# Turning tiles 6 to 8 beside the preceding tile, and the last image's copies in GpSimd's queue

## The chip, the core and the metric

One core of one Trainium2 chip runs the kernel. The time is that of the device in microseconds (us) for one execution, as the median of several; a second figure is the span of one profiled execution, from its first to its last instruction. TensorE (PE), VectorE (DVE), ScalarE (ACT) and GpSimd (POOL) compute; SyncE (SP) only issues transfers, and GpSimd issues some as well. All transfers run on the core's 16 DMA engines, SP's through the queue q1 and GpSimd's through q0.

## What is computed

The input is eight images of 128 channels and 96 x 96 pixels. Each is normalised by groups (32 groups of 4 channels), and cut into 576 patches of 4 x 4 pixels. A small router scores the patches; the 144 best of each image go through an expert (three convolutions), are weighted by their score, and are added to the image at their place.

```python
patches = ...                                   # (b, 576, c, 4, 4) of the normalised image
scores = sigmoid(logits).reshape(b, 576)
top_vals, top_idx = top_k(scores, 144)
sel = take_along_axis(patches, top_idx)         # (b * 144, c, 4, 4)
y = pixel_unshuffle(sel, 2)
y = silu(bn(conv2d(y, ew1)))                    # 512 -> 64 channels, 1x1
y = silu(bn(conv2d(y, dww, groups=64, pad=1)))  # depthwise 3x3
y = bn(conv2d(y, ew2))                          # 64 -> 512 channels
refined = pixel_shuffle(y, 2) * top_vals
out = x + scattered(refined, top_idx)
```

## The kernel before

The output is written twice. First every patch row of 8 KB is copied from `in_patches` to `out_x` unchanged, DRAM to DRAM, in three chunks of 192 rows (1.57 MB) for each image: `copy_chunk`, line 217, all issued by SP. Then the selected rows are overwritten. The 8 x 144 selected patches make nine tiles of 128 (`TILES`), so a tile straddles two images. Tile m is gathered by GpSimd (`gather`, line 252) from `in_patches` into one of five buffers `sel[m % 5]`, goes through the expert, is added to itself there by `refine` on VectorE (line 495), and is scattered by GpSimd to `out_x` (`scatter`, line 259). A scatter waits for both refines of its tile and for all copies of images m-1 and m, since it overwrites rows that the copies write; a gather of tile 5 or later waits for the scatter that frees its buffer, m-5.

Every engine runs a loop over steps t, written out by hand, and semaphores tie the engines together. Image t is averaged and routed in step t; its ranking and the search for the indices of its patches follow one step later (`RANKED`); tile t-3 goes through the expert in step t (`EXPERT`). From t = 8 on there are no more images and only tiles 5 to 8 are left, the tail. On SP the order is: six loads of image 0, the weights, loads of images 1 and 2, then the loads of later images as buffers come free with copies between them, and behind the last load all copies that are left, in order of image; at the end SP waits for all copies and scatters. On GpSimd step 8 (r = 7) is: gather 7, gather 8, scatter 4; the steps after it are scatters 5, 6, 7 and 8.

For a tile TensorE does, in order: `turn` (line 618, 16 transposes of `sel` in two halves j into the PSUM tile `pairs`), `conv1` (line 629, 16 matmuls into `hid`), `depthwise` (line 641) and `conv2` (line 649, both halves, again into `pairs`). Between them ScalarE reads: `normalise_turned` (line 338) after each half of the turn, giving `sel_t`; `hidden1` after conv1, `hidden2` after depthwise. Since turn and conv2 of every tile use the same two halves of `pairs`, the turn of tile m waits, half by half, for the refine of tile m-1. The PSUM tile `misc` holds the router's results of an image up to its scores; after the scores of the last image nothing uses it. `find` (line 608) is the matmul that turns the ranking of image r into the indices that gather r reads; in step 8 `find(7)` stands first on TensorE, ahead of the turn of tile 5.

Of the kernel before, what the change touches and what calls it, by code (L numbers as in the profile page):

```python
# [37 lines left out]
SELS = 5  # L38
DVE_PIECES, POOL_PIECES = (1, 2, 3), (4, 5)
# [22 lines left out]
def build(nc, x, patches, small_pack, wide_pack, out):  # L62
    ctx = ExitStack()
    with ctx:  # L64
# [140 lines left out]

        def span_of(n):
            return min(2 * TILE, (TOPK * n) % TILE + TOPK) if n < B - 1 else 2 * TILE

        block = ctx.enter_context(nc.Block())

        @block.sync
        def _(sp):
            def load_chunk(n, q):
                sp.dma_start(X[n % SLOTS][:, q * CH_PIX:(q + 1) * CH_PIX],  # L214
                             x[n, :, q * CH_PIX:(q + 1) * CH_PIX]).then_inc(load[n][q], 16)

            def copy_chunk(n, q):
                r = slice(n * NP + q * CH_ROWS, n * NP + (q + 1) * CH_ROWS)
                sp.dma_start(out[r, :].rearrange("(b a) w -> a b w", b=2),  # L219
                             patches[r, :].rearrange("(b a) w -> a b w", b=2)).then_inc(copied[n][q], 16)  # L220

            for p in range(PIECES):
                sp.dma_start(X[0][:, p * PC_PIX:(p + 1) * PC_PIX],
                             x[0, :, p * PC_PIX:(p + 1) * PC_PIX]).then_inc(first[p], 16)
            sp.dma_start(small[:, :], small_pack).then_inc(small_in, 16)
            sp.dma_start(wide, wide_pack).then_inc(wide_in, 16)
            for n in (1, 2):
                for q in range(CHUNKS):
                    load_chunk(n, q)
            copies = iter([(n, q) for n in range(B) for q in range(CHUNKS)])  # L230
            copy_chunk(*next(copies))
            for n in range(3, B):
                image_free(sp, n - SLOTS)
                for q in range(CHUNKS):
                    load_chunk(n, q)
                    if q != 1:
                        copy_chunk(*next(copies))
            for n, q in copies:
                copy_chunk(n, q)
            for n in range(B):  # L240
                for q in range(CHUNKS):
                    sp.wait_ge(copied[n][q], 16)
            for m in range(TILES):
                sp.wait_ge(scattered[m], 16)

        @block.gpsimd
        def _(pool):
# [48 lines left out]
            for t in range(B + EXPERT + 2):  # L296
# [10 lines left out]
                if r == B - 1:  # L307
                    gather(B)
                if 0 <= m:
                    scatter(m)  # L310

        @block.scalar
        def _(act):
# [24 lines left out]
            def normalise_turned(m, j):  # L338
                act.wait_ge(turned_ps, 2 * m + j + 1)
                cut = min(TILE, (TOPK * m) % TILE if m < B else TILE)  # L340
                for n, part in ((m - 1, slice(0, cut)), (m, slice(cut, TILE))):
                    if part.start < part.stop:
                        done = nc.scalar.activation(  # L343
                            sel_t[:, :, :, j, part].rearrange("c r i s -> c i r s"),
                            pairs[:, j, :, :].rearrange("c i (r s) -> c i r s", r=4)[:, :, :, part],
# [20 lines left out]
            for t in range(B + EXPERT + 1):  # L366
# [5 lines left out]
                if 0 <= m:  # L372
                    normalise_turned(m, 0)
                    normalise_turned(m, 1)
# [11 lines left out]
                if a == B - 1:  # L386
                    scores(a)
                if 0 <= m:
                    hidden2(m)
                if a < B - 1:  # L390
                    scores(a)
# [182 lines left out]
        def _(pe):  # L574
# [43 lines left out]
            def turn(m, j):  # L618
                if j == 0:
                    pe.wait_ge(gathered[m], 16)  # L620
                if m:
                    pe.wait_ge(refined, 2 * m - 1 + j)
                v = sel[m % SELS][:, :].rearrange("s (i j r c) -> s i j r c", i=2, j=2, r=4)
                for i in range(2):
                    for r in range(4):
                        done = nc.tensor.transpose(pairs[:, j, i, TILE * r:TILE * r + TILE], v[:, i, j, r, :], s_at("ident"))  # L626
# [22 lines left out]
            def conv2(m, j):  # L649
                pe.wait_ge(h2_ready, m + 1)  # L650
                pe.wait_ge(turned_read, 2 * m + j + 1)
                for i in range(2):
# [8 lines left out]
            for t in range(B + EXPERT + 1):  # L661
                a, r, m = t, t - RANKED, t - EXPERT
                if r == B - 1:
                    find(r)
                if 0 <= m:
# [3 lines left out]
                if 0 <= m:  # L669
                    turn(m, 1)  # L670
                if a < B:
# [11 lines left out]
                if a == B - 1:  # L683
                    own_scores(a)
                if 0 <= m:
                    depthwise(m)
                    conv2(m, 0)
# [63 lines left out]
```

## Time and profile before

| | |
|---|---|
| median of 3 runs | 246.89 us (246.54 to 247.34) |
| the profiled execution's own time | 246.62 us |
| its span | 244.8 us |
| mean granted TensorE clock | 0.81 |
| moved by DMA | 95.98 MB, mean 392 GB/s |
| busy: TensorE, VectorE, ScalarE, GpSimd | 153.1, 145.1, 148.3, 81.2 us |

The page gives the busy time of each engine, the span in 40 equal slices, the DMA queues, the chain of waits that ended last and the costliest groups of instructions. The timeline lists instructions in order of time, merged where equal ones follow each other, with the idle time before them and what ended it. The view of stretches gives busy time by engine, the granted clock of TensorE and the DMA share for any part of the span. A granted clock of 1.00 is 2.4 GHz, one of 0.50 is 1.2 GHz.

### The profile page before, as it was taken

To read this page: it belongs to the slowest core of one execution; us is meant where nothing else is said; L and a number is where in the kernel's file an instruction comes from. 1 tells how busy PE (TensorE), PEld (TensorE's weight loads), DVE (VectorE), ACT (ScalarE), POOL (GpSimd) and SP (SyncE) were. 2 spreads that over 40 slices of the span, in tenths; PEclk is the share of its full clock that TensorE was granted. 3 is DMA by queue.
4 is the path that set the end of the run, shared out by engine and by line. 5 is a ranking of instruction groups with operands and counts; after the bars stand their busy time and mean duration, and the time that the engine had idled before them with its cause. 6 is when DMAs were issued, how large, how long until landed. Compare 5 with 4: busy or idle time off the path is not lost.

```text
span 244.8 us, 2465 instructions
## 1 busy us (share of the span) xinstructions
PE 153.1 (63%) x780; PEld 101.0 (41%) x780; DVE 145.1 (59%) x339; ACT 148.3 (61%) x195; POOL 81.2 (33%) x94
## 2 busy tenths in 40 slices
PE   0000323723864887698588669884979957667750
PEld 0000112612652555463446365653575934434430
DVE  3984788799768549857894688339358004041230
ACT  2780899987946995979896669645340243241310
POOL 0032291761851391168109510951040131001011
PEclk9999999999999955575977556655665599999996
DMA  6999999999999999999999999999999999999936
GB/s 254 423 431 424 432 428 405 404 419 424 432 418 425 423 420 430 422 426 431 424 402 425 429 416 408 357 345 339 403 356 345 396 403 400 406 411 344 395 133 278
DMA packets 11772, 95.98 MB, mean 392 GB/s; under 512 B 1136, under 2 KB 1136, under 8 KB 2160
## 3 DMA queue, kind: packets, MB, share of 16 engines
q1 hardware_dynamic: 9168, 76.96, 78.2%
q0 software_dynamic: 2592, 18.88, 18.9%
q8 instruction: 6, 0.10, 0.2%
q14 instruction: 6, 0.05, 0.1%
HBM read 86.39 MB, written 47.19 MB: 546 GB/s over the span
## 4 chain that ended last, share of the span: by engine, by line
DMA 51%; SPq 38%; issue 4%; ACT 2%; DVE 2%; POOLq 1%; POOL 0%
SPq L219 32%; DMA x<-in_x 32%; DMA out_x<-in_patches 19%; SPq L214 6%; ACT junk L319 2%; DVE pooled L401 1%; POOLq L64 0%; POOL out_x L265 0%; DVE first_sum L410 0%; DVE neg_first L412 0%; POOLq L264 0%
## 5 line engine op out<-in xcount | busy, mean ns | idle before, releaser
L319 ACT ACTIVATE junk<-x,neg_first 128x1536 uint8<-128x1536 f32 x48 | 75.1, 1567 | 18.3 <-DVE neg_first L412 9.7
L401 DVE TENSOR_REDUCE pooled<-x 128x96 f32<-128x1536 f32 x34 | 58.3, 1741 | 17.3 <-DMA x<-in_x 17.0
L495 DVE SCALAR_TENSOR_TENSOR sel<-pairs,coef,sel 128x1024 f32<-128x1024 f32 x18 | 22.5, 1278 | 39.8 <-PE pairs L657 39.8
L343 ACT ACTIVATE sel_t<-pairs,shift,rstd 128x1024 f32<-128x1024 f32 (+7 forms) x32 | 24.6, 828 | 35.0 <-PE pairs L626 35.0
L287 POOL TENSOR_TENSOR sum<-x 128x768 f32<-128x768 f32 x14 | 25.4, 1811 | 36.7 <-issue 29.1
L626 PE MATMUL pairs<-small,sel 128*128 128x128 f32 x144 | 28.3, 363 | 6.6 <-DVE sel L495 6.5
L454 DVE SCALAR_TENSOR_TENSOR beaten<-score,small,order 128x576 uint8<-128x576 f32 (+1 forms) x40 | 31.7, 814 | 0.3
L626 PEld LDWEIGHTS pairs<-small,sel 128*128 128x128 f32 x144 | 23.6, 193 | 15.9 <-issue 13.0
L636 PE MATMUL hid<-sel_t,small 128*64 128x256 f32 x144 | 25.6, 518 | 6.3 <-ACT sel_t L343 6.3
L657 PE MATMUL pairs<-w,h 64*128 64x512 f32 x72 | 27.2, 847 | 0.0
L614 PEld LDWEIGHTS finds<-small,onehot 128*128 128x128 f32 (+13 forms) x160 | 20.9, 203 | 5.6 <-issue 5.2
L614 PE MATMUL finds<-small,onehot 128*128 128x2 f32 (+13 forms) x160 | 22.0, 259 | 0.0
L587 PE MATMUL misc<-pooled,rw_img 128*64 128x288 f32 x32 | 9.3, 678 | 20.2 <-DVE rw_img L436 20.2
L265 POOL DMA_INDIRECT out_x<-sel,index x9 | 9.4, 1049 | 36.5 <-DMA out_x<-in_patches 28.2
L250 POOL TENSOR_TENSOR rstd<-var_eps,minus_half 128x1 f32<-128x1 f32 x8 | 8.0, 1002 | 40.6 <-DVE var_eps L431 40.6
L636 PEld LDWEIGHTS hid<-sel_t,small 128*64 128x64 f32 x144 | 12.7, 182 | 14.9 <-ACT sel_t L343 7.4
L577 PE MATMUL misc<-sums,small 128*128 128x1 f32 x16 | 3.9, 311 | 22.6 <-DVE sums L509 17.2
L256 POOL DMA_INDIRECT sel<-in_patches,index x9 | 9.1, 1010 | 26.0 <-issue 21.2
L654 PE MATMUL pairs<-b,ones 64*128 64x512 f32 x36 | 13.8, 761 | 5.9 <-ACT h L356 5.9
L289 POOL TENSOR_TENSOR sum<-sum 128x384 f32<-128x384 f32 x14 | 14.0, 1001 | 1.1
L645 PE MATMUL hid<-h,taps 128*128 128x128 f32 x72 | 12.4, 325 | 2.7 <-ACT h L351 2.7
L356 ACT ACTIVATE h<-hid,small,bn 128x256 f32<-128x256 f32 x9 | 5.1, 564 | 14.0 <-PE hid L645 14.0
(68 smaller groups left out, 182.2 us busy)
## 6 DMA issues: line engine op xcount, KB each, us to landing
out_x<-in_patches SPq DMA_DIRECT2D x24, 1536.0 KB, 45.7
x<-in_x SPq DMA_DIRECT2D x21, 1536.0 KB, 39.1
x<-in_x SPq DMA_DIRECT2D x6, 768.0 KB, 7.9
sel<-in_wide SPq DMA_DIRECT2D x1, 768.0 KB, 13.6
small<-in_small SPq DMA_DIRECT2D x1, 656.0 KB, 12.2
sel<-in_patches,index POOLq DMA_INDIRECT x9, 11.4
out_x<-sel,index POOLq DMA_INDIRECT x9, 14.4
```

Source lines behind the costliest of these rows:

```text
L214: sp.dma_start(X[n % SLOTS][:, q * CH_PIX:(q + 1) * CH_PIX], x[n, :, q * CH_PIX:(q + 1) * CH_PIX]).then_inc(load[n][q], 16)
L219: sp.dma_start(out[r, :].rearrange("(b a) w -> a b w", b=2), patches[r, :].rearrange("(b a) w -> a b w", b=2)).then_inc(copied[n][q], 16)
L287: nc.gpsimd.tensor_tensor(s4, v[:, :, 0:2, :], v[:, :, 2:4, :], ALU.add).then_inc(pool_step, 1)
L319: nc.scalar.activation(junk[:, p % 2, :], X[n % SLOTS][:, p * PC_PIX:(p + 1) * PC_PIX], ACT.Square, bias=neg_first[:, n % 2:n % 2 + 1], ac ...
L343: done = nc.scalar.activation(sel_t[:, :, :, j, part].rearrange("c r i s -> c i r s"), pairs[:, j, :, :].rearrange("c i (r s) -> c i r s", ...
L401: nc.vector.tensor_reduce(pooled[:, n % 2, p * PC_P:(p + 1) * PC_P].rearrange("c (g w) -> c g w", w=GH), X[n % SLOTS][:, p * PC_PIX:(p + 1 ...
L454: done = nc.vector.scalar_tensor_tensor(out=beaten[0:p, g, :], in0=score[0:p, n % 2, :], scalar=ids[0:p, n, g, 1:2], in1=order[0:p, at:at ...
L495: nc.vector.scalar_tensor_tensor(out=v, in0=pairs[:, j], scalar=coef[:, m:m + 1], in1=v, op0=ALU.mult, op1=ALU.add).then_inc(refined, 1)
L614: done = nc.tensor.matmul(FOUND[m][0:width], onehot[0:p, g, TILE * m:TILE * m + width], ids[0:p, n, g, :], start=g == 0, stop=g == NRB - 1)
L626: done = nc.tensor.transpose(pairs[:, j, i, TILE * r:TILE * r + TILE], v[:, i, j, r, :], s_at("ident"))
L636: done = nc.tensor.matmul(hid[HID * i:HID * i + HID, 0, :], w1[:, r * HID:(r + 1) * HID], sel_t[:, r, i, :, :].rearrange("c j s -> c (j s) ...
L657: done = nc.tensor.matmul(pairs[:, j, i, :], h2[half, j, :], w2[half, :], start=False, stop=True)
```

## The change

The turn of tiles 6, 7 and 8 (`TAIL` = 6) writes to `misc` instead of `pairs`, both halves into the same two banks one after the other, so that it no longer waits for the refine of the tile before but for the scores of the last image and for ScalarE's reading of the half before. It moves into the step of the preceding tile: on TensorE the first half stands between conv1 and depthwise of tile m, the second between depthwise and conv2; on ScalarE the first normalisation stands ahead of hidden2 of tile m, the second behind it. conv2 of these tiles gets a wait for the refine of the tile before, since `pairs` has no other guard any more. In step 8 `find(7)` moves behind the turn of tile 5. Of the copies, the three chunks of image 7 leave SP's list; GpSimd issues them between gather 8 and scatter 4.

```diff
--- before.py
+++ after.py
@@ -36,6 +36,7 @@
 TILE = 128
 TILES = B * TOPK // TILE
 SELS = 5
+TAIL = 6
 DVE_PIECES, POOL_PIECES = (1, 2, 3), (4, 5)
 RANKED, EXPERT = 1, 3
 
@@ -203,8 +204,16 @@
             eng.wait_ge(square_done, (n + 1) * PIECES)
             pooled_by(eng, n)
 
+        def turned(m, j):
+            return pairs[:, j] if m < TAIL else misc
+
         def span_of(n):
             return min(2 * TILE, (TOPK * n) % TILE + TOPK) if n < B - 1 else 2 * TILE
+
+        def copy_chunk(eng, n, q):
+            r = slice(n * NP + q * CH_ROWS, n * NP + (q + 1) * CH_ROWS)
+            eng.dma_start(out[r, :].rearrange("(b a) w -> a b w", b=2),
+                          patches[r, :].rearrange("(b a) w -> a b w", b=2)).then_inc(copied[n][q], 16)
 
         block = ctx.enter_context(nc.Block())
 
@@ -213,11 +222,6 @@
             def load_chunk(n, q):
                 sp.dma_start(X[n % SLOTS][:, q * CH_PIX:(q + 1) * CH_PIX],
                              x[n, :, q * CH_PIX:(q + 1) * CH_PIX]).then_inc(load[n][q], 16)
-
-            def copy_chunk(n, q):
-                r = slice(n * NP + q * CH_ROWS, n * NP + (q + 1) * CH_ROWS)
-                sp.dma_start(out[r, :].rearrange("(b a) w -> a b w", b=2),
-                             patches[r, :].rearrange("(b a) w -> a b w", b=2)).then_inc(copied[n][q], 16)
 
             for p in range(PIECES):
                 sp.dma_start(X[0][:, p * PC_PIX:(p + 1) * PC_PIX],
@@ -227,16 +231,16 @@
             for n in (1, 2):
                 for q in range(CHUNKS):
                     load_chunk(n, q)
-            copies = iter([(n, q) for n in range(B) for q in range(CHUNKS)])
-            copy_chunk(*next(copies))
+            copies = iter([(n, q) for n in range(B - 1) for q in range(CHUNKS)])
+            copy_chunk(sp, *next(copies))
             for n in range(3, B):
                 image_free(sp, n - SLOTS)
                 for q in range(CHUNKS):
                     load_chunk(n, q)
                     if q != 1:
-                        copy_chunk(*next(copies))
+                        copy_chunk(sp, *next(copies))
             for n, q in copies:
-                copy_chunk(n, q)
+                copy_chunk(sp, n, q)
             for n in range(B):
                 for q in range(CHUNKS):
                     sp.wait_ge(copied[n][q], 16)
@@ -306,6 +310,8 @@
                     gather(r)
                 if r == B - 1:
                     gather(B)
+                    for q in range(CHUNKS):
+                        copy_chunk(pool, B - 1, q)
                 if 0 <= m:
                     scatter(m)
 
@@ -342,7 +348,7 @@
                     if part.start < part.stop:
                         done = nc.scalar.activation(
                             sel_t[:, :, :, j, part].rearrange("c r i s -> c i r s"),
-                            pairs[:, j, :, :].rearrange("c i (r s) -> c i r s", r=4)[:, :, :, part],
+                            turned(m, j)[:, :, :].rearrange("c i (r s) -> c i r s", r=4)[:, :, :, part],
                             ACT.Identity, scale=rstd[:, n:n + 1], bias=shift[:, n:n + 1])
                 done.then_inc(turned_read, 1)
 
@@ -369,7 +375,7 @@
                     channel_sums(a)
                 if n < B:
                     square(n, 0)
-                if 0 <= m:
+                if 0 <= m < TAIL:
                     normalise_turned(m, 0)
                     normalise_turned(m, 1)
                 if n < B:
@@ -385,8 +391,12 @@
                     square(n, 4)
                 if a == B - 1:
                     scores(a)
+                if TAIL - 1 <= m < B:
+                    normalise_turned(m + 1, 0)
                 if 0 <= m:
                     hidden2(m)
+                if TAIL - 1 <= m < B:
+                    normalise_turned(m + 1, 1)
                 if a < B - 1:
                     scores(a)
                 if n < B:
@@ -618,12 +628,15 @@
             def turn(m, j):
                 if j == 0:
                     pe.wait_ge(gathered[m], 16)
-                if m:
+                if m >= TAIL:
+                    pe.wait_ge(score_ready, B)
+                    pe.wait_ge(turned_read, 2 * m + j)
+                elif m:
                     pe.wait_ge(refined, 2 * m - 1 + j)
                 v = sel[m % SELS][:, :].rearrange("s (i j r c) -> s i j r c", i=2, j=2, r=4)
                 for i in range(2):
                     for r in range(4):
-                        done = nc.tensor.transpose(pairs[:, j, i, TILE * r:TILE * r + TILE], v[:, i, j, r, :], s_at("ident"))
+                        done = nc.tensor.transpose(turned(m, j)[:, i, TILE * r:TILE * r + TILE], v[:, i, j, r, :], s_at("ident"))
                 done.then_inc(turned_ps, 1)
 
             def conv1(m):
@@ -649,6 +662,8 @@
             def conv2(m, j):
                 pe.wait_ge(h2_ready, m + 1)
                 pe.wait_ge(turned_read, 2 * m + j + 1)
+                if m >= TAIL:
+                    pe.wait_ge(refined, 2 * m - 1 + j)
                 for i in range(2):
                     half = slice(HID * i, HID * i + HID)
                     nc.tensor.matmul(pairs[:, j, i, :], ones[half, :], b2[half, :], start=True, stop=False)
@@ -660,14 +675,14 @@
             pe.wait_ge(small_in, 16)
             for t in range(B + EXPERT + 1):
                 a, r, m = t, t - RANKED, t - EXPERT
-                if r == B - 1:
-                    find(r)
-                if 0 <= m:
+                if 0 <= m < TAIL:
                     turn(m, 0)
                 if a < B:
                     mean(a)
-                if 0 <= m:
+                if 0 <= m < TAIL:
                     turn(m, 1)
+                if r == B - 1:
+                    find(r)
                 if a < B:
                     variance(a)
                     router(a)
@@ -682,8 +697,13 @@
                     find(r)
                 if a == B - 1:
                     own_scores(a)
+                if TAIL - 1 <= m < B:
+                    turn(m + 1, 0)
                 if 0 <= m:
                     depthwise(m)
+                if TAIL - 1 <= m < B:
+                    turn(m + 1, 1)
+                if 0 <= m:
                     conv2(m, 0)
                 if a < B - 1:
                     own_scores(a)
```

## Rows read from the trace of the kernel before

**Rows 1.** Page, busy time by engine and the slices: TensorE, DMA share in tenths.

```profile
PE 153.1 (63%) x780; PEld 101.0 (41%) x780; DVE 145.1 (59%) x339; ACT 148.3 (61%) x195; POOL 81.2 (33%) x94
DMA  6999999999999999999999999999999999999936
```

**Rows 2.** Chain of waits, its last long piece: start us, us, what.

```profile
188.66 46.80 DMA out_x<-in_patches
```

**Rows 3.** Timeline of GpSimd from 193 us: start us, us, operation, idle before.

```profile
193.36 0.96 POOL L256 DMA_INDIRECT sel<-in_patches,index  x1 [10.24 <-issue]
199.11 0.94 POOL L256 DMA_INDIRECT sel<-in_patches,index  x1 [4.79 <-DMA out_x<-sel,index]
...
236.25 0.96 POOL L265 DMA_INDIRECT out_x<-sel,index  x1 [13.30 <-DMA out_x<-in_patches]
239.23 0.96 POOL L265 DMA_INDIRECT out_x<-sel,index  x1 [2.02 <-DVE sel L495]
```

**Rows 4.** Stretches: length, busy by engine, granted TensorE clock, DMA share, GB/s.

```profile
164.00:172.00 8.00, 3.86 (x18) 2.93 (x17) 6.71 (x24) 4.18 (x5) 1.07 (x1) 0.50 0.98 333
...
198.00:218.00 20.00, 14.76 (x102) 9.19 (x98) 4.95 (x4) 6.00 (x9) 2.92 (x3) 1.00 1.00 410
...
233.00:237.50 4.50, 3.60 (x20) 2.02 (x20) 1.02 (x1) 0.76 (x2) 0.96 (x1) 1.00 0.14 60
237.50:244.80 7.30, 0.02 (x2) 0.00 (x0) 1.45 (x2) 0.00 (x0) 0.96 (x1) 0.69 0.70 287
200.00:244.80 44.80, 26.76 (x176) 16.40 (x176) 9.90 (x8) 11.88 (x18) 4.93 (x6) 0.95 0.86 342
```

**Rows 5.** Timeline, 190 to 245 us: tile 6, turn of 7, refines of 8.

```profile
208.67 1.95 PE L636 MATMUL hid<-sel_t,small 128*64 128x256 f32 x16 [1.75 <-ACT sel_t L343]
...
213.10 0.50 PE L654 MATMUL pairs<-b,ones 64*128 64x512 f32 x2 [0.66 <-ACT h L356]
...
214.51 2.48 DVE L495 SCALAR_TENSOR_TENSOR sel<-pairs,coef,sel 128x1024 f32<-128x1024 f32 x2 [8.73 <-PE pairs L657]
214.53 1.02 PE L657 MATMUL pairs<-w,h 64*128 64x512 f32 x4
...
215.94 2.19 PE L626 MATMUL pairs<-small,sel 128*128 128x128 f32 x16 [0.39 <-DVE sel L495]
...
217.04 2.79 ACT L343 ACTIVATE sel_t<-pairs,shift,rstd 128x896 f32<-128x896 f32 x4 [3.99 <-PE pairs L626]
...
219.88 1.95 PE L636 MATMUL hid<-sel_t,small 128*64 128x256 f32 x16 [1.75 <-ACT sel_t L343]
...
236.48 2.48 DVE L495 SCALAR_TENSOR_TENSOR sel<-pairs,coef,sel 128x1024 f32<-128x1024 f32 x2 [8.29 <-PE pairs L657]
```

**Rows 6.** Timeline, 150 to 196 us: finds, conv1, a refine, the turn of 5.

```profile
152.28 2.39 PE L614 MATMUL finds<-small,onehot 128*128 128x2 f32 x20
...
172.64 3.32 PE L636 MATMUL hid<-sel_t,small 128*64 128x256 f32 x16
...
187.62 4.69 PE L614 MATMUL finds<-small,onehot 128*128 128x2 f32 x20
187.74 1.28 DVE L495 SCALAR_TENSOR_TENSOR sel<-pairs,coef,sel 128x1024 f32<-128x1024 f32 x1 [0.25 <-PE pairs L657]
...
192.25 3.67 PE L626 MATMUL pairs<-small,sel 128*128 128x128 f32 x16
```

**Rows 7.** Page, DMA issues: the gathers, count, median us from issue to landing.

```profile
sel<-in_patches,index POOLq DMA_INDIRECT x9, 11.4
```

**Rows 8.** DMA queues, 200 to 234 us: packets, MB, share (q1 SP's, q0 GpSimd's).

```profile
q1 hardware_dynamic: 1116, 8.41, 64.5%
q0 software_dynamic: 657, 4.73, 33.8%
```

**Rows 9.** DMA queues, 198 to 218 us, SP's queue.

```profile
q1 hardware_dynamic: 559, 4.24, 52.0%
```

**Rows 10.** DMA queues, 178 to 184 us, in which only SP's queue moved data.

```profile
q1 hardware_dynamic: 277, 2.09, 100.6%
```

## The prediction

> **What bounds the kernel now.** I read the page's slices first. The DMA engines are at 9 tenths in nearly every slice up to the last three, and only there does the digit fall [rows 1]. No compute engine is above two thirds of the span, so the transfers are the resource, and the end of the kernel is the only place where they are not used. The chain of waits says what opens that hole: its last long piece is the wait for the last copy of in_patches to out, which lands at 188.66 + 46.80 = 235.46 us [rows 2]. Only then may GpSimd issue the scatter of tile 7 (236.25), because its rows overlap images 6 and 7; the scatter of tile 8 follows at 239.23 and ended its own wait on VectorE's refine, not on a copy [rows 3]. The view by stretches prices the hole: between 233 and 237.5 us the engines are 0.14 busy, that is 4.5 x 0.86 = 3.9 us of nothing, while in the stretch after it the two scatters run alone [rows 4].
>
> So two things end within four us of each other: the copies (235.46) and tile 8's arithmetic (its second refine ends at 236.48 + 2.48 = 238.96 [rows 5]). Whichever of the two is moved alone uncovers the other. The change moves both.
>
> **Part 1, the turning.** In the tail each tile is a serial loop. From the start of conv1 of tile 6 (208.67) to that of tile 7 (219.88) is 11.21 us [rows 5]: conv1 1.95, then hidden1, depthwise and hidden2 (2.48 us, from 210.62 to 213.10), conv2 (213.10 to 215.55, 2.45 us), then the 16 transposes of the next tile (2.19) and ScalarE's two normalisations (2.79), and only then the next conv1. Afterwards the transposes of tile m+1 go to misc, which nothing uses after the last scores, and stand between conv1 and depthwise and between depthwise and conv2. What is left in series per tile, from the end of one conv1 to the end of the next: 8 transposes 1.10 (half of 2.19), one normalisation 1.40 (half of 2.79) and about 0.05 of handover, 8 transposes 1.10, conv2 2.45, conv1 1.95: 8.05 us. Hidden1 and depthwise lie beside the first turn and the normalisation; hidden2 is queued on ScalarE behind that normalisation and lies beside the second turn; the second normalisation lies beside conv2. If that cover were gone each tile would pay up to the 2.48. The gain is 11.21 - 8.05 = 3.2 us for each of three tiles. The added waits cost nothing: misc is free since the last scores, ahead of find(7); the turns into it wait for normalisations that are in the sum; and conv2's new wait for the refine of the tile before is met some 5 us ahead.
>
> The price is in front of it. find(7) now stands behind turn(5) on TensorE instead of ahead of it. Before, find ran from 187.62 for 4.69 us and the turn from 192.25 for 3.67, both at the lower clock [rows 6]. Now the turn runs from 187.7 to 191.4 (its second half needs tile 4's second refine, which ends at 187.74 + 1.28 = 189.0 [rows 6], before the first half is through), and find ends at 196.1 if it still takes 4.69, or 193.8 if the clock has risen and it takes the 2.39 of another find [rows 6]. Behind find are queued index, gather 7 and conv1 of tile 5. Gather 7 was issued 1.05 us after find's end [rows 3, 6], so it goes out at 194.9 to 197.2 and with the median 11.4 us of the page [rows 7] it lands at 206.3 to 208.6. Gather 8 still waits for scatter 3 (issue 199.11 [rows 3], landing 210.5). I take the late end: conv1 of tile 5 ends at 196.1 + 1.95 = 198.1, that of tile 6 at 206.2, then the turn of tile 7 waits 2.4 us for its gather (depthwise of tile 6 stands behind it, and scatter 6 behind that, which has other waits anyway); conv1 of tile 7 ends at 216.6, that of tile 8 at 224.7, and the rest of tile 8 takes what tile 6 takes now from the end of conv1 (210.62) to that of its refines (214.51 + 2.48), 6.4 us. Refine of tile 8 ends at about 231, with the fast find at 228.7: 8 to 10 us earlier than now. This alone is worth little, as the copies would still land at 235.46 and scatter 7 is already issued right after that; scatter 8 could follow sooner, but its issue ends at 240.2 now, about when scatter 7's 1.05 MB are through (237.2 + 2.6 at 410 GB/s), so that some tenths are to be had.
>
> **Part 2, the copies of image 7.** Three copies of 1.57 MB leave SP's queue. GpSimd issues them behind gather 8, at about 200 to 204 us at the 0.95 us of its own indirect DMAs (half as many rows again, so 0.95 to 1.5 each; no row shows a direct copy from GpSimd). Scatters 4 to 8 stand behind them in GpSimd's queue. Scatter 4 will land some 15 us later than now, and nobody but SP's last wait asks for it: gathers 7 and 8 need scatters 2 and 3. SP itself, with its issue gone, just waits.
>
> The DMA time is now summed from 200 us, when gather 8 is out. From there to the end the kernel moves 342 GB/s x 44.8 us = 15.3 MB [rows 4]; by queue, up to 234 us, 8.41 MB of copies and 4.73 MB of gathers and scatters, and after it scatters 7 and 8 with 2.10 [rows 8]. The same bytes are left after the change, in another order, and the rate depends on what runs with what:
> - gather or scatter beside copies: 410 GB/s over 198 to 218 us, SP's queue holding 52.0% of the engines' time, an even share [rows 4, 9];
> - copies alone: 2.09 MB over 178 to 184 us, all on SP's queue, 348 GB/s [rows 10];
> - scatters alone: the last stretch moves its 2.1 MB with a share of 0.70 in 7.3 us [rows 4], so 2.1 in 5.1 busy us, 410 in mid-stream.
>
> Step 1: gathers 7 and 8 beside SP's copies, 2.1 + 2.1 MB at 410: 10.2 us. Gather 7 starts later than now, by which SP's queue is some 0.45 MB further on at 200. Step 2: what is left of the copies, 8.47 (8.41 and the 0.06 missing to 15.3) - 0.45 - 2.1 = 5.9 MB, 1.2 from SP (the rest of image 6) and 4.7 from GpSimd (image 7), with nothing else beside it as scatters 4 and 5 wait in line: at 348, 17.0 us. Step 3: scatters 4, 5, 6 with 3.15 MB at 410, 7.7 us, and scatters 7 and 8 with all that follows to the span's end as now, 7.3 us. Together 42.2 us, so the span ends at 242.2. Against 244.8 that is -2.6 us.
>
> For this the queue must never run dry. Image 7's copies have their data by about 227.2, and with the 2.5 us that now pass between the fall of the DMA share (233 [rows 4]) and the landing (235.46), scatter 7 can be issued at about 230.5 and scatter 8 some 1.3 us behind it; scatters 4 to 6 keep the engines busy until 234.9. With even shares SP's 1.2 MB are through at about 217, so the copies of image 6 land well before that. Tile 8's refine (231) meets it with 4 us in hand.
>
> **Where both sides of an unknown lie.** Two copy streams side by side exist nowhere in the trace. Their rate lies between 333 GB/s (the slowest 8 us row, 164 to 172 [rows 4]) and the mixed 410: step 2 then takes 17.7 or 14.4 us. I take 348, the row with copies only, since the traffic is the same and only the queue differs. Scatters alone could be no faster than 348 either: step 3 grows by 1.4 us. GpSimd's issue, 3 to 5 us, is hidden behind the gathers' data.
>
> The Trainium skill (DMA: Bandwidth & Descriptors, Issuing engines are not separate DMA queues) states that DMAs started from different engines run on the same 16 DMA engines and interleave, so that spreading them brings no bandwidth. By that rule two copy streams stay at 348, and the sum is mine; against it stands only that two queues together showed 410 in this trace, and by that the sum would be rival A's.
>
> **The rivals.** The profiled execution took 246.62 us with a span of 244.8, and the runs' median is 246.89, so a span of 242.2 means 246.89 - 2.6 = 244.3.
> A, two queues of copies run at the mixed rate: step 2 takes 14.4 instead of 17.0, 241.7. For it: 410 whenever both queues were active. Against: there one of the two touched DRAM on one side only.
> B, the unmixing eats the gain. Now the scatters lie beside copies, at 410; afterwards copies run against copies and scatters against nothing. If copies fall to 300, under the slowest row's 333, step 2 takes 19.7 us and the time is 247.0, no change; at 270 it is 249.
> C, slower: TensorE falls to the lower level in the tail. Rows at that level: conv1 3.32 [rows 6], a turn 3.67 for both halves, find 4.69; conv2 doubled 4.9; a tile takes 3.3 + 3.7 + 1.45 + 4.9 = 13.3 us, tile 8's refine ends at 196.1 + 3 x 13.3 + 12.5 = 248.5, and the time is some 10 us longer, near 256. It decides from a tile of about 11 us, where the refine passes 239. For it: the granted clock was 0.50 in 164 to 172 and the thin find now stands right before the tail. Against: it was 1.00 from 198 us on with TensorE 14.76 of 20 us busy [rows 4], and the new loop leaves it less idle.
>
> **How the numbers follow.** Forecast 0.63 (about 242.7 to 245.9), A 0.13, B 0.13 with a further 0.05 in which the copies are slower still, at 247.7 to 249, and C 0.06. The range takes in A's 241.7 with a little below it, the forecast and the lower half of B: 241.4 to 246.9; about 0.2 stays out. A measurement of this kernel tells about 0.3% (0.74 us) from no change. Faster by more: the forecast and A, 0.76; within: B, 0.13; slower: 0.05 + 0.06 = 0.11.
>
> **What would show it right or wrong.** In the profile after: conv1 starts in the tail about 8 us apart instead of 11.2, with one longer step before tile 7; gather 7 issued at 195 to 197; no stretch with a DMA share under 0.9 between 200 and 238; scatter 7 issued near 230 and landing late because it stands in line; copies with 340 to 360 GB/s between 210 and 227. Wrong would be a hole in the DMA share before the last scatters (then a wait has taken the place of the old one), a tail set by refine, or a copy phase far from 348.

## The result, and the profile after

| | before | after |
|---|---|---|
| median of 14 runs each | 247.08 us | 246.35 us |
| ratio of after to before | | 0.9953, 95% interval 0.9930 to 0.9976 |
| span of the profiled execution | 244.8 us | 244.3 us |

The kernel became faster by about half a per cent, by the interval 0.6 to 1.7 us. The ratio is an estimate over the runs and not the quotient of the two medians, which is 0.9970 (0.7 us); the changed kernel run again, below, gave 0.9944. The prediction was 244.3 us, a gain of 2.6 us (1.05%); the time lies in its range, the size of the gain is less than half of what was forecast. The two profiled executions lie 0.5 us apart.

The slices of the page after, DMA share in tenths and GB/s, are those of [rows 1] and show the hole gone and something else in its place:

```profile
DMA  7999999999999999999999999999999999999994
GB/s 251 424 434 425 427 425 413 409 396 424 430 429 425 416 428 433 423 422 429 431 391 428 421 425 421 357 339 337 400 357 349 357 410 421 396 327 309 377 427 178
```

All slices but the first and the last are at 9 now, but three of them, at 214 to 232 us, move only 309 to 377 GB/s, where the kernel before had 411, 344 and 395. (The share says how long the engines are occupied, the GB/s what they get done; a busy engine can be a slow one.) The timeline of GpSimd, which answers to [rows 3] (start us, us, operation, idle before it and what ended it):

```profile
194.60 0.96 POOL L260 DMA_INDIRECT sel<-in_patches,index  x1 [10.16 <-issue]
200.88 0.94 POOL L260 DMA_INDIRECT sel<-in_patches,index  x1 [5.32 <-DMA out_x<-sel,index]
201.82 2.05 POOL L215 DMA_DIRECT2D out_x<-in_patches  x3
...
224.11 0.96 POOL L269 DMA_INDIRECT out_x<-sel,index  x1 [17.61 <-DMA out_x<-in_patches]
231.69 0.96 POOL L269 DMA_INDIRECT out_x<-sel,index  x1 [6.62 <-DMA out_x<-in_patches]
232.96 0.96 POOL L269 DMA_INDIRECT out_x<-sel,index  x1 [0.30 <-issue]
```

GpSimd issues the three chunks in 2.05 us, and scatter 7 goes out at 231.69 instead of 236.25, scatter 8 right behind it. The stretches after (length, busy by engine, granted TensorE clock, DMA share, GB/s), as in [rows 4]:

```profile
198.00:210.00 12.00, 10.01 (x73) 6.92 (x73) 2.48 (x2) 6.43 (x10) 5.01 (x6) 1.00 1.01 411
...
220.00:228.00 8.00, 4.95 (x34) 2.62 (x30) 3.38 (x3) 1.13 (x2) 0.96 (x1) 1.00 0.98 305
212.00:228.00 16.00, 12.46 (x88) 7.58 (x84) 6.12 (x5) 4.56 (x6) 0.96 (x1) 1.00 0.99 320
228.00:238.00 10.00, 0.00 (x0) 0.00 (x0) 0.00 (x0) 0.00 (x0) 1.93 (x2) 0.53 1.00 424
238.00:244.30 6.30, 0.00 (x0) 0.00 (x0) 0.00 (x0) 0.00 (x0) 0.00 (x0) 0.50 0.44 186
```

These are the three steps of the sum: gathers beside copies at 411, copies with nothing beside them at 320, scatters alone at 424; and then 6.3 us in which the engines are less than half busy. The kernel before moved 385 GB/s in the same 16 us, with scatters among the copies:

```profile
212.00:228.00 16.00, 11.46 (x76) 6.96 (x75) 4.76 (x4) 4.48 (x7) 0.96 (x1) 1.00 1.01 385
```

The arithmetic of the tail, answering to [rows 5, 6]:

```profile
191.00 2.56 PE L624 MATMUL finds<-small,onehot 128*128 128x2 f32 x20
...
193.49 2.75 PE L649 MATMUL hid<-sel_t,small 128*64 128x256 f32 x16
...
196.17 1.91 PE L639 MATMUL misc<-small,sel 128*128 128x128 f32 x8
...
203.10 1.95 PE L649 MATMUL hid<-sel_t,small 128*64 128x256 f32 x16
...
205.56 1.09 PE L639 MATMUL misc<-small,sel 128*128 128x128 f32 x8 [0.52 <-DMA sel<-in_patches,index]
...
211.66 1.95 PE L649 MATMUL hid<-sel_t,small 128*64 128x256 f32 x16
...
219.39 1.95 PE L649 MATMUL hid<-sel_t,small 128*64 128x256 f32 x16
...
225.23 2.48 DVE L505 SCALAR_TENSOR_TENSOR sel<-pairs,coef,sel 128x1024 f32<-128x1024 f32 x2 [4.33 <-PE pairs L672]
```

The conv1 (L649) of tiles 5 to 8 start 9.6, 8.6 and 7.7 us apart instead of 11.2, and tile 8's refines end at 227.7 instead of 239.0. Scatter 8 is issued 5 us after that: the arithmetic is no longer near the end of the kernel.

### The profile page after: what moved, and what is told of

It reads as the page before. It is cut to its first block and busy times, and to the rows that moved or that the text cites. A ratio compares the mean times of both kernels' runs of the same rounds, so it can differ in the third digit from the quotient of the medians.

```text
span 244.3 us, 2468 instructions
## 1 busy us (share of the span) xinstructions
PE 151.4 (62%) x780; PEld 100.3 (41%) x780; DVE 145.0 (59%) x339; ACT 147.6 (60%) x195; POOL 83.2 (34%) x97
## 5 line engine op out<-in xcount | busy, mean ns | idle before, releaser
L349 ACT ACTIVATE sel_t<-pairs,shift,rstd 128x384 f32<-128x384 f32 (+7 forms) x22 | 16.4, 813 | 17.1 <-PE pairs L639 17.1
L672 PE MATMUL pairs<-w,h 64*128 64x512 f32 x72 | 26.7, 829 | 0.0
L649 PE MATMUL hid<-sel_t,small 128*64 128x256 f32 x144 | 26.4, 530 | 0.0
L624 PEld LDWEIGHTS finds<-small,onehot 128*128 128x128 f32 (+13 forms) x160 | 20.2, 198 | 4.2 <-issue 3.9
L639 PE MATMUL pairs<-small,sel 128*128 128x128 f32 x96 | 20.0, 376 | 2.6 <-DVE sel L505 2.6
L624 PE MATMUL finds<-small,onehot 128*128 128x2 f32 (+13 forms) x160 | 21.1, 254 | 0.0
L639 PEld LDWEIGHTS pairs<-small,sel 128*128 128x128 f32 x96 | 16.8, 204 | 9.9 <-issue 7.5
L649 PEld LDWEIGHTS hid<-sel_t,small 128*64 128x64 f32 x144 | 13.0, 187 | 10.0 <-issue 7.6
L491 DVE TENSOR_TENSOR coef<-finds,carried 128x1 f32<-128x1 f32 x7 | 1.1, 159 | 24.2 <-PE finds L624 24.2
```

Source lines behind the costliest of these rows:

```text
L349: done = nc.scalar.activation(sel_t[:, :, :, j, part].rearrange("c r i s -> c i r s"), turned(m, j)[:, :, :].rearrange("c i (r s) -> c i r ...
L624: done = nc.tensor.matmul(FOUND[m][0:width], onehot[0:p, g, TILE * m:TILE * m + width], ids[0:p, n, g, :], start=g == 0, stop=g == NRB - 1)
L639: done = nc.tensor.transpose(turned(m, j)[:, i, TILE * r:TILE * r + TILE], v[:, i, j, r, :], s_at("ident"))
L649: done = nc.tensor.matmul(hid[HID * i:HID * i + HID, 0, :], w1[:, r * HID:(r + 1) * HID], sel_t[:, r, i, :, :].rearrange("c j s -> c (j s) ...
L672: done = nc.tensor.matmul(pairs[:, j, i, :], h2[half, j, :], w2[half, :], start=False, stop=True)
```

## The experiments

**What each part is worth.** Theory: the copies' place and the turning must go together, since each alone uncovers the other. Rival: one of them carries it all. (Ratios are to the kernel before, with the 95% interval in brackets; the diffs are cut to the lines that matter.) First the turning alone, with all copies on SP:

```diff
-            copies = iter([(n, q) for n in range(B - 1) for q in range(CHUNKS)])
+            copies = iter([(n, q) for n in range(B) for q in range(CHUNKS)])
...
                     gather(B)
-                    for q in range(CHUNKS):
-                        copy_chunk(pool, B - 1, q)
```

> The turning as in the changed kernel, all copies in SP's queue as before. By the prediction's part 1 the refines of tile 8 end near 228, but the copies of image 7 still land at 235.5, scatter 7 goes out at 236.3 and scatter 8 at 237.5 instead of 239.2: a span shorter by 0 to 0.5 us, ratio 0.998 to 1.000. The rival that the arithmetic of tile 8 set the end expects 1.6 us, ratio 0.993.

Measured: ratio 1.0003 (0.9985 to 1.0022), nothing, and the timeline of GpSimd has the scatters where they were expected:

```profile
237.00 0.96 POOL L269 DMA_INDIRECT out_x<-sel,index  x1 [13.46 <-DMA out_x<-in_patches]
238.26 0.96 POOL L269 DMA_INDIRECT out_x<-sel,index  x1 [0.30 <-issue]
```

Scatter 7 still waits for the copies, and scatter 8, although ready, for scatter 7's turn. Then the copies alone; the edit is the reverse, the kernel before with `copy_chunk` moved out of SP's block and these lines:

```diff
-            copies = iter([(n, q) for n in range(B) for q in range(CHUNKS)])
+            copies = iter([(n, q) for n in range(B - 1) for q in range(CHUNKS)])
...
                     gather(B)
+                    for q in range(CHUNKS):
+                        copy_chunk(pool, B - 1, q)
```

> The copies of image 7 in GpSimd's queue as in the changed kernel, the turning as before. Tile 8's second refine ends at 239 as before; scatters 4 to 7 are through by about 238.5, so scatter 8 is issued at 239.2 into an empty queue and lands 4.6 us later: span 244.5 to 244.9, ratio 0.999 to 1.001. The rival that the copies alone carry the gain expects the 0.995 of the whole change.

Measured: ratio 0.9967 (0.9940 to 0.9994), an interval that overlaps most of the whole change's. It leaves out 1, though its upper end still touches the 0.999 to 1.001 that was expected; the theory that the copies alone bring nothing is the less likely one. The timeline of GpSimd in this run shows why:

```profile
232.00 0.96 POOL L265 DMA_INDIRECT out_x<-sel,index  x1 [4.79 <-DMA out_x<-in_patches]
236.88 0.96 POOL L265 DMA_INDIRECT out_x<-sel,index  x1 [3.92 <-DVE sel L497]
```

Scatter 8 does wait for tile 8's refine, but only until 236.88, not 239.2. In this execution find(7) ran at the upper clock level, in 2.66 us, and the whole tail 2.3 us earlier; and the DMA share stays at 1.00 until 237, so scatters 4 to 7 were not through before that. The rival fits better: the copies' place carries most of the gain, if not all. What the turning adds to it, 0.9967 against 0.9953 and 0.9944, lies inside the intervals.

**Why only half of it.** The prediction's 348 GB/s for the copies became 320, its largest miss. Theory 1: GpSimd's queue moves copies more slowly. Theory 2: copies with nothing beside them are slower than the short stretch of [rows 10] showed, on any queue. A kernel of copies alone, one execution of it, in six stages; a bracket names the issuing engine and the image that it copies, and each stage begins when the one before has landed:

```text
(SP, 0); (GpSimd, 1); (SP, 2) with (GpSimd, 3); (GpSimd, 4, plain rows); (SP, 5, plain rows); (SP, 6) with (ScalarE, 7)
```

> Only the copies from in_patches to out are left, no loads, no arithmetic, no scatters, so the output is the input. They run in six stages, each begun when the one before has landed: image 0 from SP; image 1 from GpSimd; images 2 (SP) and 3 (GpSimd) together; image 4 from GpSimd and image 5 from SP with each chunk as 192 plain rows instead of 96 pairs; images 6 (SP) and 7 (ScalarE's queue) together. Theory 1, the queue: a copy moved by GpSimd's queue is slower than one by SP's. Then stage 1 runs at 350 GB/s and stage 2 at 300 to 320, stage 3 between them, and two other queues (stage 6) at 350. Theory 2, the mixture: copies with nothing beside them are slow on every queue, and what differs is only how long they run alone. Then stages 1 and 2 have the same rate. Theory 3, the row order: stage 4 is clearly faster than stage 2.

It took 133.98 us. Its stretches (length, GpSimd's busy time, granted clock, DMA share, GB/s), from stages 1, 2, 3, 5 and 6:

```profile
4.00:8.00 4.00, 0.00 (x0) 1.00 1.00 369
8.00:15.00 7.00, 0.00 (x0) 1.00 1.01 330
20.00:24.00 4.00, 0.00 (x0) 1.00 1.00 377
24.00:31.00 7.00, 0.00 (x0) 1.00 0.99 328
40.00:44.00 4.00, 0.00 (x0) 1.00 1.03 365
44.00:60.00 16.00, 0.00 (x0) 1.00 1.00 328
...
88.00:95.00 7.00, 0.00 (x0) 1.00 0.95 309
104.00:108.00 4.00, 0.00 (x0) 1.00 1.02 367
108.00:127.00 19.00, 0.00 (x0) 1.00 0.98 324
```

SP's queue (first pair), GpSimd's (second), both (third) and SP's with ScalarE's (last) give the same: some 370 GB/s in the first 4 us, 324 to 330 after that. Plain rows are not clearly faster: SP's sank to 309, and counted from one stage's first issue to the next stage's an image took 16.6 us from GpSimd and 17.1 from SP as plain rows, 17.4 and 17.0 as pairs. Theory 1 falls, and with it rival A of the prediction: it is not the queue. The rate sinks as a run of copies goes on, and a stretch of 6 us, as in [rows 10], is too short to show it. The Trainium skill (DMA: Bandwidth & Descriptors, Issuing engines are not separate DMA queues) states that DMAs started by different engines run on the same 16 DMA engines and interleave, so that a second issuing engine saves only the time of issuing. These rows agree with it: two queues of copies move 328, no more than one.

A second kernel of transfers alone, again one execution, asks what runs beside the copies:

```text
stage 1: SP copies images 0, 1, 2
stage 2: SP copies images 3, 4; GpSimd loads 9 x 128 rows
stage 3: GpSimd: chunk, load, chunk, load, chunk, load
stage 4: GpSimd: chunk, store, chunk, store, chunk, store
```

> Transfers alone, no arithmetic and no refined patches, so the output is the input. Four stages, each begun when the one before has landed: (1) SP copies images 0 to 2 in a row, 14.2 MB with nothing beside; (2) SP copies images 3 and 4 while GpSimd loads nine tiles of 128 rows from DRAM, 9.4 and 9.4 MB; (3) GpSimd alone: chunk and load in turn, three of each; (4) GpSimd alone: chunk and store from SBUF in turn, three of each. Theory: copies in a row begin near 370 GB/s, sink within 10 us to 305 to 330 and stay there; beside loads all move at 390 to 415; in turn in one queue the 16 DMA engines soon stand at different places of the list, so that copies and loads or stores run side by side and the mean is 375 to 400. Rival: in one queue each kind goes at its own rate, copies at 320 and loads or stores at 420, which for 4.7 and 3.1 MB is a mean of 355; then the alternation gained by something else.

Measured in 152.8 us, the stretches of stages 1, 2, 3 and 4:

```profile
4.00:8.00 4.00, 0.00 (x0) 1.00 1.03 391
8.00:44.00 36.00, 0.00 (x0) 1.00 1.00 313
56.00:92.00 36.00, 0.00 (x0) 1.00 1.01 424
100.00:108.00 8.00, 0.04 (x1) 1.00 1.01 353
108.00:116.00 8.00, 0.00 (x0) 1.00 1.01 426
124.00:128.00 4.00, 0.07 (x1) 1.00 0.94 344
128.00:140.00 12.00, 0.00 (x0) 1.00 1.01 404
```

Copies alone: 391, then 313 for 36 us. As many bytes of copies as of loads, side by side: 424 together, where the two in turn, at 313 and at the 424 of the scatters alone above, would give 360. In turn in one queue: 353 and 344 in the first 8 and 4 us, then 426 and 404; over 16 us each that is 390 and 389, above the 355 that the two rates in turn would give. So what moves beside the copies decides the rate, and in a single queue the order of its list does. What the change paid for closing the hole is that it put some 5.9 MB of copies (the prediction's sum) in a row.

**Versions that keep the mixture.** If that is so, the same bytes in another order must be faster. Chunk and scatter in turn in GpSimd's queue:

```diff
                     gather(B)
-                    for q in range(CHUNKS):
-                        copy_chunk(pool, B - 1, q)
+                if 0 <= r - (B - 1) < CHUNKS:
+                    copy_chunk(pool, B - 1, r - (B - 1))
                 if 0 <= m:
                     scatter(m)
```

> As the changed kernel, but GpSimd issues the three chunks of image 7 and scatters 4, 5 and 6 in turn: chunk, scatter, chunk, scatter, chunk, scatter. The bytes of the queue are the same and only their order differs. Theory: the sinking of the copy rate is a matter of many copies in a row; broken up by scatters it stays at 350 to 400, which over 5.9 MB gives back 1.5 to 3 us, ratio 0.985 to 0.993. Rival: copies and scatters in one queue never run side by side, each goes at its own rate, and the last chunk lands later, with scatter 6 as its only cover: ratio 0.995 to 1.000.

Measured: 244.97 us, ratio 0.9903 (0.9877 to 0.9929), the fastest of all; the changed kernel repeated on the same chip took 246.33 us (0.9944). Its stretches:

```profile
212.00:228.00 16.00, 13.63 (x94) 7.93 (x90) 6.42 (x6) 4.57 (x7) 1.01 (x1) 1.00 1.01 394
228.00:232.00 4.00, 0.00 (x0) 0.00 (x0) 0.88 (x1) 0.00 (x0) 0.00 (x0) 0.75 1.00 410
232.00:236.00 4.00, 0.00 (x0) 0.00 (x0) 0.00 (x0) 0.00 (x0) 1.09 (x2) 0.50 0.44 184
236.00:243.00 7.00, 0.00 (x0) 0.00 (x0) 0.00 (x0) 0.00 (x0) 0.85 (x1) 0.50 0.73 300
```

The 16 us that moved 320 GB/s now move 394. A hole is back ahead of scatter 7 (share 0.44), since only scatter 6 stands behind the last chunk. The next kernel tries to close it with two scatters there:

```diff
-                if 0 <= r - (B - 1) < CHUNKS:
-                    copy_chunk(pool, B - 1, r - (B - 1))
+                for q in ((0,), (1, 2))[r - (B - 1)] if 0 <= r - (B - 1) < 2 else ():
+                    copy_chunk(pool, B - 1, q)
```

> As the alternation of chunks and scatters, but the order in GpSimd's queue is chunk, scatter 4, chunk, chunk, scatter 5, scatter 6. The alternation kept the copies at 395 GB/s but had only scatter 6 behind the last chunk, and a hole of some 3 us came back ahead of scatter 7. Theory: with scatters 5 and 6 behind the last chunk the hole closes, at the price of two chunks in a row: span 241.5 to 242.5, ratio 0.983 to 0.990. Rival: two chunks in a row already sink the rate as three do, and what the hole gives is lost there: ratio 0.991 to 0.996.

Measured: 0.9931 (0.9907 to 0.9955), in the rival's range and not below the alternation. Two chunks in a row let 212 to 232 us fall to 358 GB/s, less far than three do, and the hole was smaller (0.92 over 232 to 240); the one paid for the other. Scatter 4 ahead of the three chunks:

```diff
                     gather(B)
-                    for q in range(CHUNKS):
-                        copy_chunk(pool, B - 1, q)
                 if 0 <= m:
                     scatter(m)
+                if r == B - 1:
+                    for q in range(CHUNKS):
+                        copy_chunk(pool, B - 1, q)
```

> As the changed kernel, but scatter 4 is issued ahead of image 7's copies instead of behind them. By the same theory 1.05 MB of copies more run beside a scatter at 410 GB/s instead of alone at 320, and 1.05 MB of scatter less alone at 424: 3.3 + 2.5 - 5.1 = 0.7 us shorter than the changed kernel, ratio 0.990 to 0.995 to the kernel before. Rival, the landing of the copies: scatter 4 is then missing as cover behind them, scatters 5 and 6 give 5 us, still more than the 2.5 to 3 us of landing and issue, so no loss is expected from it; a time over 0.996 would speak for it.

Measured: 0.9969 (0.9951 to 0.9987), no better than the changed kernel and above the 0.996 that was to speak for the rival. Its chunks stayed in a row (350 GB/s over 212 to 230, against 330 in the changed kernel). And only the last chunk in GpSimd's queue:

```diff
-            copies = iter([(n, q) for n in range(B - 1) for q in range(CHUNKS)])
+            copies = iter([(n, q) for n in range(B) for q in range(CHUNKS)][:-1])
...
-                    for q in range(CHUNKS):
-                        copy_chunk(pool, B - 1, q)
+                    copy_chunk(pool, B - 1, CHUNKS - 1)
```

> As the changed kernel, but only the last of image 7's three chunks goes through GpSimd's queue; the other two stay with SP. Theory (copies with nothing beside them sink to 305 to 340 GB/s on any queue, beside gathers and scatters all move at 410): SP's queue then has 6.4 MB from 200 us on against 5.8 MB of gathers, one chunk and scatters 4 and 5 in GpSimd's, so that nearly all copies run beside something else; copies end near 232, scatter 6 covers 2.6 us of their landing, span 243.0 to 243.8, ratio 0.990 to 0.995. Rival: what sets the end is when the last copy lands on its slowest DMA engine; with SP's queue and GpSimd's ending together there is no cover left, a hole of 2 to 3 us comes back before scatter 7, span 244.5 to 245.5, ratio 0.998 to 1.002.

Measured: 0.9972 (0.9948 to 0.9997). The first half of the theory held, 386 GB/s over 212 to 228; but the hole before scatter 7 came back at 234 to 239 us with a share of 0.12, as the rival said. (The profiled execution took 247.96 us, 1.3 more than the median of this kernel, so the hole may be smaller in others.)

**What the hole is.** All copies on SP as in the turning alone, but scatter 6 held back so that it fills it:

```diff
                             pool.wait_ge(copied[n][q], 16)
+                if m == B - 2:
+                    pool.wait_ge(copied[B - 1][0], 16)
```

> The turning as in the changed kernel, all copies in SP's queue, and scatter 6 also waits for the first chunk of image 7, so that its data moves where the hole was. Theory: the hole of 3.9 us ahead of scatter 7 is there because nothing is left to move while the last copy's landing, the issue and the start of scatter 7 pass; filled with scatter 6 the copies land about 2 us earlier and the span shrinks by 1.5 to 2 us, ratio 0.992 to 0.994. Rival: the 16 DMA engines end their copies at different times, and what looks like a hole is mostly the slower ones catching up; then 0 to 0.5 us.

Measured: slower, 1.0038 (1.0010 to 1.0065). The stretches of this run:

```profile
220.00:230.00 10.00, 3.62 (x20) 2.02 (x20) 2.48 (x2) 0.68 (x2) 0.96 (x1) 0.86 1.01 347
230.00:234.00 4.00, 0.00 (x0) 0.00 (x0) 0.00 (x0) 0.00 (x0) 0.00 (x0) 0.50 0.93 307
234.00:240.00 6.00, 0.00 (x0) 0.00 (x0) 0.00 (x0) 0.00 (x0) 0.61 (x1) 0.50 0.26 111
```

and SP's queue at 234 to 236 us in it (packets, MB, share):

```profile
q1 hardware_dynamic: 17, 0.09, 10.8%
```

Scatter 6 was issued at 228.16 and did move late, but the hole stayed, and scatter 7 went out at 239.39. In these two microseconds SP's queue moved 0.09 MB, after them 0.02 more, and yet its last copy landed only at about 238.6. That fits the rival: most DMA engines were through and a few were not, and more work in the other queue does not shorten that. The trace does not separate the engines, so this is argued and not shown; that scatter 6's own rows held the last copies up is not ruled out. That the time would grow neither had expected, and why it did stays open: from 220 to 230 us this run moved 347 GB/s and the turning alone 355, which is 0.08 MB or 0.2 us. (The profiled execution took 249.46 us, 1.2 more than the median.)

**The turning once more, and more copies early.** The alternation, with the turning of the kernel before; the edit is against that kernel, and SP's list is cut as in the copies alone:

```diff
                     gather(B)
+                if 0 <= r - (B - 1) < CHUNKS:
+                    copy_chunk(pool, B - 1, r - (B - 1))
                 if 0 <= m:
                     scatter(m)
```

> The alternation of chunks and scatters with the turning as in the kernel before, so that tile 8's refines end at 236.6 to 239. In the alternation with the changed turning scatter 8 was issued at 235.9. Theory: the turning matters only where the transfers are through before tile 8 is; here scatter 8 would go out at 237 to 239.3, 1 to 3 us later, while scatter 7's 1.05 MB take 2.6 us: span 243.5 to 245, ratio 0.992 to 0.998. Rival, that the turning is worth nothing in any case: the 0.990 of the alternation.

Measured: 0.9915 (0.9882 to 0.9948), not to be told from 0.9903, nor from the 0.992 at which the theory's range begins. In its profile tile 8's refines ended at 235.6, ahead of the 236.6 to 239 that the theory needs, and scatter 8 went out at 236.03 right behind scatter 7: the case in which the turning would count did not come up. The last: three copies instead of two with the loads of each image from 3 on.

```diff
                 for q in range(CHUNKS):
                     load_chunk(n, q)
-                    if q != 1:
-                        copy_chunk(sp, *next(copies))
+                    copy_chunk(sp, *next(copies))
```

> As the changed kernel, but SP issues three copies with the three loads of each image from 3 on instead of two, so that five copies (7.9 MB) move from the stretch without loads to the one with loads. Theory: beside loads copies cost what loads cost, 425 GB/s together, and 5 chunks less are copied alone at 320 to 350, which saves up to 3 us of transfer, if the loads, which come later by a fifth, do not hold up the images: then a ratio of 0.985 to 0.992. Rival: the loads were already just in time, image 7 is routed some 5 us later and the tail with it, ratio 1.00 to 1.02.

Measured: 1.0089 (1.0054 to 1.0124), as the rival had it. The timeline of GpSimd, in an execution of 251.4 us, the slowest of six with a median of 250.07:

```profile
210.95 0.96 POOL L259 DMA_INDIRECT sel<-in_patches,index  x1 [10.65 <-issue]
...
243.67 0.96 POOL L268 DMA_INDIRECT out_x<-sel,index  x1 [5.85 <-DVE sel L504]
```

Gather 7 goes out at 210.95 instead of 194.60, and scatter 8, at 243.67, waited for the arithmetic again. The mixture gave what it should, 389 GB/s over 150 to 200 us instead of 365; but the copies between them held the loads up, VectorE waited 33.3 us for images instead of 11.0, and that was more than the mixture gave.

The changed kernel was run again beside two of these:

> The changed kernel again, on the same chip as the next two. Ratio 0.993 to 0.998 as before.

Measured: 0.9944 (0.9920 to 0.9967); its profile has 320 GB/s over 212 to 228 us again.

## Why the prediction was right or wrong

**The size: step 2, too fast.** "At 348, 17.0 us" is the term that failed, the price of copies with nothing beside them. The rate was 320 over 212 to 228 us and 305 at its end; the 5.11 MB of that stretch took 16 us where 348 would have given 14.7. That is 1.3 us. The row was read rightly, but it was a stretch of 6 us between mixtures, and the two kernels of transfers show that a run of copies begins at 365 to 391 and sinks to 313 to 330. The lower bound (333) was not low enough either. Part 2 asked whether a second queue changes the rate; the question was how long the copies run alone. Rival B named the mechanism, "the unmixing eats the gain", and priced it right in kind: with 320 it took about half of the gain, where 300 would have taken all.

**The size: the end of step 3.** At 228 us 424 x 10 + 186 x 6.3 = 5.4 MB were left, by the prediction 5.24 at 227.2. That is 0.8 us of time and 0.17 MB (0.4 us), together 1.2 us of the miss, the loss of step 2 as it stands at 228 us; the rest of the 2.1 us between the forecast span (242.2) and the measured one, 0.9 us, lies behind it. The last 6.3 us have a DMA share of 0.44, while scatters 7 and 8 of the kernel before, begun out of a hole, had 0.70 in 7.3 us [rows 4]; I carried those 7.3 us over as they were. Taken finer, the end of the changed kernel tails off:

```profile
238.00:240.00 2.00, 0.00 (x0) 0.00 (x0) 0.00 (x0) 0.00 (x0) 0.00 (x0) 0.50 0.88 373
240.00:241.00 1.00, 0.00 (x0) 0.00 (x0) 0.00 (x0) 0.00 (x0) 0.00 (x0) 0.50 0.60 254
241.00:242.00 1.00, 0.00 (x0) 0.00 (x0) 0.00 (x0) 0.00 (x0) 0.00 (x0) 0.50 0.37 156
242.00:243.00 1.00, 0.00 (x0) 0.00 (x0) 0.00 (x0) 0.00 (x0) 0.00 (x0) 0.50 0.04 16
```

The kernel before still moved 442 GB/s at 242 to 243 us, its last full microsecond. So part of the idle time went from ahead of the scatters to behind them. That the engines drift apart in a long queue and end one after the other is my reading of the falling share; the drift of single engines was not recorded.

**Right:** the hole closed (share 0.98 to 1.03 until 238 us); scatter 7 went out at 231.7 (230.5 forecast) and was not late for anything; GpSimd's issue was hidden, 2.05 us instead of 3 to 5; the scatters alone ran at 424 (410). C came for 4 us only: right behind find(7), from 194 to 198 us, the granted clock is 0.57 on average, conv1 of tile 5 takes 2.75 us instead of 1.95 and the first half turn of tile 6 1.91 instead of 1.10; from 198 to 228 us the clock is 1.00, and no slower kernel came of it.

**Part 1** held in its numbers: 7.7 to 8.6 us a tile after the first (8.05), refines done at 227.7 (228.7 to 231), the turn alone worth nothing (1.0003). That is in part luck: its wait of 2.4 us for gather 7 was half a microsecond, as the clock made conv1 and the half turn before it 1.6 us slower and the gather landed at about 205.5, 0.8 us ahead of the 206.3 that belong to the fast find. The fast find itself (2.56 us) moves the gather and conv1 alike and cannot shorten that wait. What failed is what was drawn from the sentence that either part moved alone uncovers the other. The copies alone did uncover tile 8's refine, scatter 8 waited 3.92 us for it, and they still gave 0.9967; with the alternation, too, the old turning cost nothing that could be measured. The wait for that refine, 239.0 in one execution of the kernel before, is 236.6 when find(7) meets the upper clock, and by then the queue had only just run dry.

**The sign** and the range (241.4 to 246.9) held; most of the range's lower half was too hopeful for the reason above.

## What to carry to other kernels

When a transfer is moved to another queue, write down what then runs beside what: here copies beside loads moved together with them at 424 GB/s, and copies in a row at 313; the order of the list (1.4 us between the changed kernel and the alternation) was worth about as much as the whole change (0.7 to 1.4 us). Take a rate from a stretch as long as the one that it is to price. And before a DMA hole is counted as a gain, look at whether the queue ahead of it lands with all engines at once: a part of it may be the slower ones, and then it may only move.

## What the hardware showed that was not expected

DRAM-to-DRAM copies in rows of 8 KB moved 365 to 391 GB/s in the first 4 us that were read of each stage and 313 to 330 from then on, on SP's and GpSimd's queue alone and with two queues together (SP's with GpSimd's, SP's with ScalarE's). Beside loads into SBUF the two together moved 424. Chunks and loads, or chunks and stores, in turn in a single queue began at 353 and 344 and reached 426 and 404 after 8 and 4 us. Why the copies sink was not tried.
